# Carrying the last rejected threshold through a bit search, and adding the larger keys by TensorE

### Which function is being tuned?

```python
# first block, per batch entry (n = 1024, k = 10240)
adj = (emb_s * emb_t) * softmax(x) / sqrt(n);  diagonal = -inf
x = x + one_hot_mask(top_k(adj.flatten(), k))     # 1.0 at the k largest, lowest index first on ties
# second block: conditioned RMS norm, attention with 16 heads, output projection
xn = rms_norm(x, g_norm) * (1 + scale) + shift
x = x + (o + o @ W_out)                            # o = attention(xn @ W_qkv)
```

### Which lines change?

A third column of `tests` carries, beside each test value, the last value that was rejected; it begins at infinity, and `copy_predicated` moves three columns instead of two. After the last step this column is used where the computed next float was, and the integer operations are left out. The final masks are made in six pieces instead of four, with one filler matmul after each on TensorE. `above` is left out: ScalarE writes sign(threshold - key) of each tile as bf16 over `keys_high`, TensorE multiplies it by a diagonal of -0.5 into the bank of `chosen`, and `add_ties` adds 0.5 on the way; `full` is lowered by 0.5 to match.

```diff
+INFINITE = 0x7F800000
+    SIGNS_FIRST = 4
-    tests = early("tests", [P, 2, 2, 2], I32)
+    tests = early("tests", [P, 2, 2, 3], I32)
+    signs = keys_high[:].bitcast(BF16).rearrange("p (t n) -> p t n", t=T)
-    whole_cuts = [0, 3072, 5632, 7168, T * N]
+    whole_cuts = [0, 1024, 2560, 4096, 5632, 7168, T * N]
 # ScalarE
+            def key_signs(t):
+                e.activation(signs[:, t, :], keys[:, t, :], ACT.Sign, scale=-1.0, bias=thr_f).then_inc(e_sign, 1)
+            e.activation(minus_half[:], ident, ACT.Copy, scale=-0.5)
+            e.wait_ge(y_up, ups_before(STEPS) + 3)
+            key_signs(0)
             for t in range(COUNTED):
                 e.wait_ge(e_cnt, t + 1)
                 e.activation(ties[:, t, :], ties[:, t, :], ACT.Copy, accum_out=tie_cnt[:, t:t + 1]).then_inc(e_act, 1)
+            for t in range(1, SIGNS_FIRST):
+                key_signs(t)
             e.wait_ge(e_part, 2)
...
+            for t in range(SIGNS_FIRST, T):
+                key_signs(t)
 # VectorE, search
+                e.memset(tests[:, 0, 0, 2:3], INFINITE).then_inc(y_init, 1)
...
+                    e.tensor_copy(after[:, :, 2], tests[:, z % 2, 0, 0:3:2])
...
-                    e.copy_predicated(after[:, 0, :], acc[:].broadcast_to([P, 2]), after[:, 1, :]).then_inc(y_up, 1)
+                    e.copy_predicated(after[:, 0, :], acc[:].broadcast_to([P, 3]), after[:, 1, :]).then_inc(y_up, 1)
...
+                found, above = tests[:, STEPS % 2, 0, 0:1], tests[:, STEPS % 2, 0, 2:3]
+                masks(STEPS, above.bitcast(F32))
                 e.tensor_copy(thr, found)
-                e.tensor_scalar(bit[:], found, 31, SIGN, ALU.arith_shift_right, ALU.bitwise_or).then_inc(y_up, 1)
...
-                e.scalar_tensor_tensor(ahead[:, 1:2], bit[:], SIGN, up, ALU.bitwise_or, ALU.bitwise_xor).then_inc(y_up, 1)
-                e.wait_ge(y_up, n + 8)
-                masks(STEPS, ahead[:, 1:2].bitcast(F32))
...
-                e.copy_predicated(thr, acc[:], ahead[:, 1:2]).then_inc(y_up, 1)
+                e.copy_predicated(thr, acc[:], above).then_inc(y_up, 1)
...
-            def above(t):
-                e.scalar_tensor_tensor(x_at(t), keys[:, t, :], thr_f, x_at(t), ALU.is_gt, ALU.add).then_inc(e_above, 1)
...
+                e.tensor_scalar(full[:], full[:], -0.5, None, ALU.add)
...
-                e.tensor_tensor(x_at(t), x_at(t), chosen_bank(t), ALU.add).then_inc(f_x2, 1)
+                e.scalar_tensor_tensor(x_at(t), chosen_bank(t), 0.5, x_at(t), ALU.add, ALU.add).then_inc(f_x2, 1)
 # VectorE, order
-            above(0)
             e.wait_ge(e_cnt, T)
             e.wait_ge(e_act, COUNTED)
             tie_ranks()
             part_row()
-            for t in range(1, OWN + 1):
-                above(t)
             conditioning()
             choose_part()
-            above(5)
-            for t in range(OWN + 1):
-                add_ties(t)
-            above(6)
-            above(7)
-            for t in range(OWN + 1, T):
+            for t in range(T):
                 add_ties(t)
 # TensorE
             def chosen(t):
+                wait(e, f_x2, t - 1)
+                e.wait_ge(e_sign, t + 1)
+                for c in range(2):
+                    e.matmul(chosen_bank(t)[:, cols(c)], minus_half[:], signs[:, t, cols(c)], start=True, stop=False)
                 e.wait_ge(e_diag, t + 1)
+                for c in range(2):
+                    e.matmul(chosen_bank(t)[:, cols(c)], full_diag[:, t, :], ties[:, t, cols(c)], start=False, stop=False)
                 e.wait_ge(e_sel, 1)
-                wait(e, f_x2, t - 1)
                 for c in range(2):
                     out_c = chosen_bank(t)[:, cols(c)]
-                    e.matmul(out_c, full_diag[:, t, :], ties[:, t, cols(c)], start=True, stop=False)
                     i = e.matmul(out_c, part_diag[:, t, :], part_sel[:, cols(c)], start=False, stop=True)
                 i.then_inc(e_mm, 1)
...
+                    if alone and (j + 1) * WIDE in cuts:
+                        keep_warm(1)
                 i.then_inc(y_sum, 1)
```

More of the change, by code:

```diff
@@ L112, in cond_block @@
     flags = early("flags", [P, 2])
-    state = early("state", [P, 2], I32)
-    tests = early("tests", [P, 2, 2, 2], I32)
-    ahead = early("ahead", [P, 2], I32)
-    flip2, bit, acc = early("flip2", [P, 2], I32), early("bit", [P, 1], I32), early("acc", [P, 1], I32)
-    allp, paramsT = early("allp", [P, P]), early("paramsT", [P, PARAMS])
+    state = early("state", [P, 1], I32)
+    tests = early("tests", [P, 2, 2, 3], I32)
+    acc = early("acc", [P, 1], I32)
+    allp, paramsT, minus_half = early("allp", [P, P]), early("paramsT", [P, PARAMS]), early("minus_half", [P, P], BF16)
     before.close()
@@ L141, in cond_block @@
     den = sb("den", [P, OWN])
-    prefix, thr = state[:, 0:1], state[:, 1:2]
+    thr = state[:, 0:1]
     thr_f = thr.bitcast(F32)
     ties = mask.rearrange("p (t n) -> p t n", t=T)
+    signs = keys_high[:].bitcast(BF16).rearrange("p (t n) -> p t n", t=T)
     banks = ctx.enter_context(nc.psum_tensor("banks", [P, 8, HALF], F32))
@@ L203, in cond_block @@
     y_init, y_mask, y_act, y_sum, y_cnt, y_up = (sem(n) for n in ("y_init", "y_mask", "y_act", "y_sum", "y_cnt", "y_up"))
-    e_cnt, e_act, e_tri, e_up, e_part, e_row, e_scan, e_sel, e_diag, e_above, e_mm = (
-        sem(n) for n in ("e_cnt", "e_act", "e_tri", "e_up", "e_part", "e_row", "e_scan", "e_sel", "e_diag", "e_above", "e_mm"))
+    e_cnt, e_act, e_tri, e_up, e_part, e_row, e_scan, e_sel, e_diag, e_sign, e_mm = (
+        sem(n) for n in ("e_cnt", "e_act", "e_tri", "e_up", "e_part", "e_row", "e_scan", "e_sel", "e_diag", "e_sign", "e_mm"))
     f_x2, f_sq, f_rs, f_diag, f_mm, f_hi, f_act, f_full, f_lo, f_low = (
@@ L673, in search @@
                 e.wait_ge(y_init, 1)
+                e.memset(tests[:, 0, 0, 2:3], INFINITE).then_inc(y_init, 1)
+                e.wait_ge(y_init, 2)
                 e.wait_ge(k_done, 2 * T)
@@ L697, in search @@
                     e.wait_ge(y_up, n + 3)
-                    e.copy_predicated(after[:, 0, :], acc[:].broadcast_to([P, 2]), after[:, 1, :]).then_inc(y_up, 1)
+                    e.copy_predicated(after[:, 0, :], acc[:].broadcast_to([P, 3]), after[:, 1, :]).then_inc(y_up, 1)
                     e.wait_ge(y_up, n + 4)
                 n = ups_before(STEPS)
-                lo, hi, up, found = flip2[:, 0:1], flip2[:, 1:2], ahead[:, 0:1], tests[:, STEPS % 2, 0, 0:1]
+                found, above = tests[:, STEPS % 2, 0, 0:1], tests[:, STEPS % 2, 0, 2:3]
@@ L728, in search @@
                 e.wait_ge(y_sum, STEPS + 1)
                 e.tensor_reduce(tot[:], banks[:, SCORE, 0:WIDE], axis=AX, op=ALU.add).then_inc(y_up, 1)
-                e.wait_ge(y_up, n + 9)
+                e.wait_ge(y_up, n + 1)
                 e.tensor_scalar(acc[:], tot[:], float(2 * (N * N - TOPK) + 1), None, ALU.is_le)
@@ L733, in search @@
                 e.memset(carry[:], 0.0)
-                e.wait_ge(y_up, n + 10)
-                e.copy_predicated(thr, acc[:], ahead[:, 1:2]).then_inc(y_up, 1)
-                e.wait_ge(y_up, n + 11)
-            def above(t):
-                e.scalar_tensor_tensor(x_at(t), keys[:, t, :], thr_f, x_at(t), ALU.is_gt, ALU.add).then_inc(e_above, 1)
+                e.wait_ge(y_up, n + 2)
+                e.copy_predicated(thr, acc[:], above).then_inc(y_up, 1)
+                e.wait_ge(y_up, n + 3)
             def tie_ranks():
@@ L786, in add_ties @@
             def add_ties(t):
-                e.wait_ge(e_above, t + 1)
                 e.wait_ge(e_mm, t + 1)
-                e.tensor_tensor(x_at(t), x_at(t), chosen_bank(t), ALU.add).then_inc(f_x2, 1)
+                e.scalar_tensor_tensor(x_at(t), chosen_bank(t), 0.5, x_at(t), ALU.add, ALU.add).then_inc(f_x2, 1)
             def conditioning():
```

### What does the profiler show before the change?

How to read it: one execution, slowest core, us unless ns; L and a number is a source line. 1 busy time by engine, 2 the same in 40 slices (tenths; PEclk the granted TensorE clock), 3 DMA queues, 4 the chain that set the end, 5 groups by cost and what they waited for, 6 DMA issues and landing times.

```text
span 736.7 us, 11200 instructions; the slowest of 8 cores (731.4 to 736.7 us)
## 1 busy us (share of the span) xinstructions
PE 657.3 (89%) x4017; PEld 539.8 (73%) x4017; DVE 563.1 (76%) x1007; ACT 467.5 (63%) x836; POOL 354.9 (48%) x280
## 2 busy tenths in 40 slices
PE   0089999999789898999999999999999999978997
PEld 0046877777427888888888888888888888866885
DVE  4987678888897237877887878869879878889734
ACT  3567767777246653776776677676776775866420
POOL 2650000000005721776876876867758755579540
PEclk9999999999889999999999999999999999999999
DMA  8992000000002003012011030030030000091003
GB/s 240 272 310 64 1 1 1 1 1 1 1 0 115 1 1 86 0 28 60 1 42 45 1 71 16 1 87 1 1 87 0 1 2 1 1 295 48 1 1 114
DMA packets 30613, 36.90 MB, mean 50 GB/s; under 512 B 1472, under 2 KB 26080, under 8 KB 29280
## 3 DMA queue, kind: packets, MB, share of 16 engines
q1 hardware_dynamic: 30560, 36.20, 16.9%
HBM read 32.00 MB, written 4.19 MB: 49 GB/s over the span
## 4 chain that ended last, share of the span: by engine, by line
PE 57%; DVE 26%; ACT 8%; issue 5%; POOL 2%; DMA 1%; SPq 0%; ACTq 0%; DVEq 0%; POOLq 0%
PE banks L1108 19%; PE banks L1281 10%; PE banks L1263 5%; DVE prob_sum L867 4%; PE banks L1293 3%; DVE mask L668 3%; DVE half_max L853 3%; PE banks L1176 3%; PE banks L1178 2%; PE banks L1148 2%; PE banks L1062 2%; PE banks L1191 2%; PE banks L1196 2%; DVE raw L830 2%; PE banks L1132 2%
## 5 line engine op out<-in xcount | busy, mean ns | idle before, releaser
L359 POOL TENSOR_TENSOR prob_low<-prob,prob_high 128x512 fp32r<-128x512 f32 x128 | 183.9, 1437 | 86.8 <-PE banks L1196 66.0
L1108 PE MATMUL banks<-w_high,xh 128*128 128x256 f32 (+1 forms) x512 | 161.1, 315 | 7.9 <-DVE values L818 4.3
L1108 PE MATMUL banks<-w_high,xl 128*128 128x256 f32 (+1 forms) x512 | 159.7, 312 | 0.0
L1108 PE MATMUL banks<-w_low,xh 128*128 128x256 f32 (+1 forms) x512 | 158.6, 310 | 0.0
L502 ACT ACTIVATE prob_high<-banks 128x512 fp32r<-128x512 f32 x128 | 76.6, 599 | 93.2 <-PE banks L1178 92.0
L867 DVE TENSOR_TENSOR prob_sum<-prob_sum,prob 128x512 f32<-128x512 f32 x112 | 119.0, 1063 | 12.4 <-ACT prob L507 11.2
L548 ACT ACTIVATE mask<-keys,tests 128x3584 bf16<-128x3584 f32 (+1 forms) x32 | 98.7, 3083 | 41.4 <-DVE tests L698 38.8
L1108 PEld LDWEIGHTS banks<-w_high,xh 128*128 128x128 f32 x512 | 97.3, 190 | 14.6 <-POOL w_low L335 5.2
L853 DVE TENSOR_REDUCE half_max<-banks 128x1 f32<-128x512 f32 x128 | 85.5, 683 | 17.7 <-PE banks L1148 17.3
L1108 PEld LDWEIGHTS banks<-w_high,xl 128*128 128x128 f32 x512 | 97.2, 190 | 2.3
L1108 PEld LDWEIGHTS banks<-w_low,xh 128*128 128x128 f32 x512 | 97.2, 190 | 1.7
(11 more groups left out here) (191 smaller groups left out, 1270.7 us busy)
## 6 DMA issues: line engine op xcount, KB each, us to landing
w_full<-in_L_cond_W_qkv SPq DMA_DIRECT2D x24, 512.0 KB, 8.9
wemb<-in_L_cond_W_emb SPq DMA_DIRECT2D x1, 8192.0 KB, 32.9
x_full<-in_L_cond_W_out SPq DMA_DIRECT2D x8, 512.0 KB, 9.8
x_own<-in_x SPq DMA_DIRECT2D x4, 512.0 KB, 9.0
x_rest<-in_x SPq DMA_DIRECT2D x4, 512.0 KB, 13.0
x_scr<-x_own SPq DMA_DIRECT2D x1, 2048.0 KB, 6.9
residual<-x_scr SPq DMA_DIRECT2D x1, 2048.0 KB, 19.8
out_x<-residual SPq DMA_DIRECT2D x8, 256.0 KB, 2.8
```

What stands on the lines that cost most here:

```text
L359: e.tensor_tensor(prob_low[:, w % 2, :], prob[:, w % 2, :], prob_high[:, w % 3, :].bitcast(F32), ALU.subtract).then_inc(t_lo, 1)
L1108: i = e.matmul(proj(t)[:, a0:3 * P], a[:, k, t * P:(t + 1) * P], b[gp % 2][:, k, a0:3 * P], start=(n == 0), stop=(n == TILE_MM - 1), skip_ ...
```

### How long did it take before?

| | before |
|---|---|
| median of the timed executions | 738.62 us |
| lowest of the timed executions | 737.03 us |
| the profiled execution's own time | 738.59 us |
| its span | 736.7 us (cores 731.4 to 736.7) |
| PE busy | 657.3 us (89%) |
| DVE busy | 563.1 us (76%) |
| ACT busy | 467.5 us (63%) |
| POOL busy | 354.9 us (48%) |

### What was predicted before the run?

The prediction placed the change on a chain of short VectorE and TensorE links between the last search step and the first transposed features. 2.1 + 0.5 + 1.0 + 0.7 - 0.9 = 3.4 us, so 738.6 to 735.2 us, range 732.9 to 737.5.

### Faster or slower?

New time over old: 0.9975, so close to no change.

| | before | after |
|---|---|---|
| median of 20 timed executions | 738.15 us | 736.25 us |
| lowest | 735.68 us | 734.64 us |
| ratio to before, 95% interval | | 0.9975 [0.9966, 0.9985] |
| profiled execution: its own time | 738.59 us | 735.72 us |
| profiled execution: span (slowest core) | 736.7 us | 733.8 us |

The change takes 1.9 us away, a quarter of a per cent; 3.4 were forecast. Two executions of before (790.52 and 770.03 us) and one of after (763.86 us) were slow ones, and such executions are left out of every ratio and of every mean over cores in this document.

The account below looks back on a forecast made before the run.

Parts of the forecast that it names:

- Threshold arithmetic: Between the found threshold and the final masks: twelve small operations go, 2.1 us less.
- The search steps were to keep their time: In the search steps: the extra two-element copy falls in VectorE's wait for TensorE's count, so no time is added.
- Final count: From the masks' start to the count's last reduction: 6.3 to 6.7 us instead of 7.16, taken as 0.5 us less.
- Choice: At the reading of the row sums: VectorE no longer adds larger keys to x first, 1.0 us less.
- Additions: From part_sel's end until six tiles are through: 7.4 us instead of 8.05, 0.7 us less.
- Between the features: Tiles 6 and 7 on TensorE's path: eight added matmuls cost 1.75 us at most, half hidden, 0.9 us back.
- The strongest way to end slower: TensorE at 1.2 GHz throughout the additions: eight tiles take some 21 us instead of ten to eleven, time about 745 us.

### Why the prediction held, and where its sum missed

The forecast was 735.2 us (732.9 to 737.5) and 736.25 us came out: within the range and faster, but the gain is 1.9 us instead of 3.4 (2.4 against the median that the forecast started from, 738.62 us). **The main cause of the outcome is the carried threshold.** It takes the arithmetic for the next float out of the way of the last count, and it shortens TensorE's idle time ahead of that count from 2.56 to 0.47 us (to nothing where fillers are added), after which its clock stayed up on every core. With it alone, counting and additions as before, the kernel took 734.99 us beside 738.66 of before, ratio 0.9952 [0.9940, 0.9964]; the rest of the change adds nothing, and the additions on TensorE take part of that back. The stages agree: the search up to the last masks got 1.2 us shorter (2.1 less 0.9 for the copies) and the last count 1.7 us, 2.9 together, and the mean of all cores' spans fell by 3.0 us (734.5 to 731.5). Point by point:

- **Threshold arithmetic, 2.1 us forecast.** The forecast counted the twelve small integer operations behind the last search step in full. Right: they are gone, and the masks follow the last step at once.
- **The search steps were to keep their time**, because the added copy of two elements would fall in VectorE's wait for TensorE's count. This step failed. The other steps do, within 0.01 us but for one (4.22 to 4.32), but step 0 grew from 5.92 to 6.61 us on all cores. VectorE's wait there was just 0.21 us. The added copy took 0.40 us and pushed the next two-element operation from ahead of a GpSimd subtraction to right behind its start, where it took 0.99 us instead of 0.23. With that one copy left out step 0 took 5.84 us, and the search 0.85 us less. The forecast put no price on it and names no row of step 0, where GpSimd is at work beside VectorE. The Trainium skill, SBUF — State Buffer, section "SBUF: two separate sides", says that VectorE and GpSimd share one port pair as an exclusive lock, which the one that starts first keeps for its whole instruction, and that a VectorE operation needs it if it runs in a mode of two ports or has two inputs in SBUF. The trace agrees with a lock: the two-element operation started 0.03 us behind the subtraction and ended with it. In which mode it ran no run here shows.
- **Final count, 0.5 us forecast beyond the arithmetic.** The direction was right and the size too small: 1.1 us against the slowest core of before (7.16 to 6.05) and 1.4 us in the mean of eight cores (7.45 to 6.05), because before seven of eight cores ran this count in part or wholly at a lowered clock. The forecast used one core's 7.16 us. For the new count it added 1.4 us up to the first matmul, 4.7 us of matmuls and something for waits, 6.3 to 6.7 us in all; 6.05 came out, so those waits did not come. The reason was not the one that it leaned on either. Smaller pieces and fillers (the `keep_warm` matmuls between them) are not what did it: with four pieces and no fillers the count took 5.73 us on every core, 0.3 us less than with them. Leaving out the arithmetic shortened TensorE's idle time from 2.56 to 0.47 us, and so kept its clock at 2.4 GHz. The arithmetic thus cost 2.1 us on VectorE and another 1.7 us (7.45 less 5.73) in the clock.
- **Choice, 1.0 us forecast**, for row sums that had waited while VectorE added the larger keys. It comes to 0.8 us in the mean of the cores (5.59 to 4.83), and to 1.0 only where TensorE's clock is up: the reader now waits for TensorE's sums, and the stage takes from 4.24 to 5.31 us. Over three profiled kernels each the means are 5.2 us with the additions on TensorE and 5.7 us with them on VectorE, so 0.5 us is the better estimate of what the stage gains.
- **Additions, 0.7 us forecast**, as six tiles were to take 7.4 us instead of 8.05. This step failed. The 8.05 us of before were those of two cores out of eight, whose clock was down just then; the six others took 7.13 to 7.14 us. After, all take 7.37 us, as forecast, so the mean is unchanged. One core's stage at a lowered clock was taken for the stage of all. That the added matmuls keep the clock up held: none of the 24 profiled cores with them took over 7.4 us, and six of the 24 without took 7.98 to 8.05.
- **Between the features, 0.9 us back.** The size was right by luck. The forecast charged eight added matmuls of 0.22 us and let half of that be hidden. There are four, two for each of the two tiles: twelve in place of eight, 2.6 us instead of 1.7. Hardly anything of them was hidden. The shortest way from the first feature to the first exponential went from 68.9 to 69.6 us, and the mean over the cores from 70.0 to 70.8.

The misses offset each other in part. In the means of the profiled cores the copies took 0.9 us that was not forecast, the additions did not give their 0.7 and the choice gave 0.2 less, while the count gave 0.9 more: 2.5 us instead of 3.4 up to the first exponential. That the time fell within the range owes something to this.

Together the additions on TensorE are a loss. Two kernels that differ in nothing else, both with four pieces and no fillers, took 736.32 us with them and 734.99 us with VectorE's additions (732.9 and 731.5 in the mean of the cores). They reach the first feature 0.9 us sooner (37.4 against 38.3 us from the last masks) and lose 1.45 us from there to the first exponential (70.9 against 69.5). Of these 0.75 us are the four added matmuls; the rest goes with a lowered clock between 240 and 265 us, which 17 of the 24 profiled cores with the additions on TensorE had and 11 of the 24 without. Whether the later arrival of tiles 6 and 7 causes that or chance does, 48 cores don't settle. Nor do the traces account for all of the 1.3 us: these stages give 0.6.

The strongest way to end slower that the forecast named, TensorE at 1.2 GHz all through the additions, didn't happen: six tiles took 7.37 us on every core.

### What carries over to other kernels?

Short scalar arithmetic on the critical path can cost twice when TensorE waits for it: here 2.1 us of its own, and 1.7 us by the lowered clock of the work behind it. Take it away first, and ask only then whether smaller pieces and fillers are still worth their matmuls; here they cost 0.3 us in the count. Where a stage's length hangs on the clock, read it on all eight cores before it goes into a sum, and look for slack in every kind of step, also in the first, where another engine may still be at work.

### What did the runs show of the hardware?

- A core's granted clock after the same idle time differs from core to core of one execution: after 2.55 to 2.56 us the same 32 matmuls took 3.82, 5.24 and 6.58 us on three of them, and the count around them 5.74, 7.2, 8.0 or 8.5 us on the eight. After 0.47 us of idle time all 16 cores of two kernels took 5.73 or 5.74 us.
- The Trainium skill, TensorE: Matmul & The Clock Gate, section "What's actually happening", calls the monitor behind the clock free-running, so that it matters where in its cycle the work falls. Times that differ between cores after the same idle time fit that; no run here moves the work within the cycle, so it isn't shown.
- A two-element VectorE operation of 0.23 us took 0.99 us when it started 0.03 us behind a GpSimd subtraction of 1.00 us; one-element operations just ahead of it kept their 0.14 us.
